# One block for the token mixing and the hedgehog attention, and another placing of statistics and yT inside the attention

## The chip, the cores and the metric

The kernel runs on one core of a Trainium2 chip. The metric is the device time of one execution in microseconds; the time of a kernel is the median of its runs.

## What is computed

Four sublayers on x of shape (8, 512, 256), each x = x + layernorm(f(layernorm(x))): a gated attention unit (GAU), a token mixing, a linear attention with hedgehog features (hh), and a mixture of experts. The change touches the second and the third:

```
# mixing, per batch: xr, xk = mixes of x and x shifted by one row
out = sigmoid(xr @ W_r.T) * (square(relu(xk @ W_k.T)) @ W_v.T)

# hedgehog attention: the 8 batches in a row form 8 sequences of 512, 16 heads of 16
q, k, v = split(x @ w_qkv.T)
p = z @ W_map.T + b;  feature(z) = concat(softmax(p), softmax(-p))      # z = q, k; 32 features a head
numer = einsum(q, cumsum(k v));  denom = max(einsum(q, cumsum(k)), 1e-6)
out = (numer / denom) @ w_out.T
```

## The kernel before

x stays in SBUF for the whole kernel, as 8 batches of 4 tiles (128 tokens x 256). Every engine runs its own instructions in the order written, and waits on semaphores. GAU and mixing share one block (`front`, L904); hh was a block of its own behind a barrier, and the experts follow in another.

**Mixing** works on a whole batch b at a time, 8 batches. TensorE: k products (L871), transposes of the next batch (L859), r products (L882), value products (L890). ACT: relu of k (L750), the shifted rows (L724), the normalisation of y of the batch before (L150 from L738), sigmoid (L760). DVE: the shifts (L786), statistics of the batch after next, the add to x (L805), y = r * kv (L796), statistics of y. POOL: the squares of k (L702, L705) and the roots and shifts of the two normalisations (L140, L146). `ahead_stats` and `ahead_root` make the statistics of batch 0 for hh.

**hh, opening.** POOL copies batch 0 to z (L1046) and fills constants (L1047 to L1049). DVE takes the mean off the rows of w_qk (L1299 to L1305). TensorE transposes z (L1332), multiplies the rows by the feature maps (L1452) and prepares w_v (L1458, L1460). ACT copies each result as its high part (fp32r) and DVE subtracts to get the low part (L1230); a product of split operands is three passes (L85 to L87). Then the first projection.

**hh, the tiles.** 32 tiles, number g = 4b + t. In one round TensorE does: feature transposes of g (L1352, into banks 0 and 1), projection and values of g+2 (L85 to L87), scores of g (L1358, L1363, into banks 4 to 7), transposes of yu of g-1 (L1370, bank 0), output product of g-2 (L1384, bank 1), in t=1 the transposes of x of the next batch (L1332), state product (L1426), attention product (L1431), transposes of y of g-1 (L1376, bank 1), new state (L1442). Since yT (transposed y) and o (output) both lie in bank 1 (`b_o`), the feature transposes wait for ACT's copy of yT, and the transposes of y for ACT's copy of o:

```python
                    if not (first and t < 2):
                        pe.wait_ge(y_ready, g - 1)
                        pe.wait_ge(yT_ready, g - 1)
                    trans_feat(par)
```

ACT in one round: qT and kT (L1121), v (L1130), two relus of scores (L1166), in t=2 and t=3 the normalisation of o of the batch before (L150), o (L1121), in t=1 the high part of xT, exp (L1135), yu, yT. In t=2 the normalisation waits for POOL's shift. DVE: totals of g+1 (L1249, L1252), projection of g+2 with its max and min (L1239, L1244, L1245), two masked scores (L1279), y = numer/denom (`divide`, L1257 to L1261); then in t=0 the statistics of x of the next batch (four BATCH_NORM_STATS2, L121, and seven operations of 128x4, L123 to L134), in t=1 the low part of xT and the same statistics of o of the batch before; then the state (L1293, L1296). POOL: features of g+1 (L1063), arguments of exp of g+2 (L1054, L1057), in t=0 the copy of x to z (L1075) and the add of batch b-2 (L1069), in t=1 and t=2 the roots.

Of the kernel before, what the change touches and what calls it, by code (L numbers as in the profile page):

```python
# [17 lines left out]
ALU = mybir.AluOpType  # L18
# [80 lines left out]
class Norm:  # L99
# [16 lines left out]
    def stats(self, nc, steps, tiles, var_ready, twice=False, minus=False):  # L116
# [3 lines left out]
        for t in range(len(tiles)):  # L120
            steps.did(nc.vector.bn_stats(self.st[:, t, :], tiles[t]))  # L121
# [527 lines left out]
def mix_layer(nc, s, w, space):  # L649
# [94 lines left out]
    def scalar(act):  # L744
        norm_z(act, 1)

        def body(b, first=False, second=False, last=False, end=False):
# [23 lines left out]
        norm_y(act, B - 1)  # L771
# [51 lines left out]
    def vector(dve, steps, affine, add):  # L823
# [10 lines left out]
        def body(b, last=False, end=False):  # L834
            if not end:
                shift(dve, 0, b + 1)
            if not (last or end):
                stats_z(steps, b + 2)
            if not end:
                dve.wait_ge(r_done, HALVES * b + HALVES)  # L840
                shift(dve, 1, b + 1)
# [21 lines left out]
    def tensor(pe, banks_free):  # L863
        pe.wait_ge(w_in, W_IN)

        def body(b, first=False, last=False):
# [31 lines left out]
        body(B - 1, last=True)  # L898

# [4 lines left out]
def front(nc, s, w):  # L904


    with ExitStack() as ctx:
# [11 lines left out]
        with ExitStack() as space:  # L919
            s.mix = mix_layer(nc, s, w, space)  # L920
        block = ctx.enter_context(nc.Block())
# [57 lines left out]
def hedgehog_layer(nc, s, w):  # L979
# [12 lines left out]
    with ExitStack() as ctx:  # L992
        sb = lambda n, shape, d=F32: ctx.enter_context(nc.sbuf_tensor("hh_" + n, shape, d))
        sem = lambda n: ctx.enter_context(nc.semaphore("hh_" + n))
        rows, maps, causal, bias, wo = early.rows, early.maps, early.causal, early.bias, early.wo
        later, ident4 = early.later, early.ident4
        row_sum, row_mean = sb("row_sum", [P, 2 * KC]), sb("row_mean", [P, 2 * KC, 1])
        off_mean = sb("off_mean", [P, P])
        wqk = Split(sb, "wqk", [P, KC, 2 * D], full=False)
        wv = Split(sb, "wv", [P, KC, D], full=False)  # L1000
        xT = Split(sb, "xT", [P, KC, T], full=False)
        z = s.z
        rs = sb("rs", [P, TT])
        bias_wide = sb("bias_wide", [P, 2, HEADS, HD])
        p = sb("p", [P, 2 * HEADS, HD])
        pmax, pmin = sb("pmax", [P, 2 * HEADS, 1]), sb("pmin", [P, 2 * HEADS, 1])
        ex = sb("ex", [P, 2 * HEADS, 2, HD])
        tot, rtot = sb("tot", [P, 4 * HEADS, 1]), sb("rtot", [P, 4 * HEADS, 1])
        feat = sb("feat", [P, 2, NF])
        v1 = sb("v1", [P, TT, HEADS, HW])  # L1010
        qT, kT = sb("qT", [P, FC * P]), sb("kT", [P, FC * P])
        att = sb("att", [P, HPC, FC, P])
        state = sb("state", [P, FC, HW])
        yu = sb("yu", [P, FC, P])
        den, rden = sb("den", [P, HEADS]), sb("rden", [P, HEADS, 1])
        y = sb("y", [P, HEADS, HD])
        yT = sb("yT", [P, KC, P])
        o = sb("o", [P, TT, D])
        zn = sb("zn", [P, TT, D])
        b_fq, b_fk, b_p, b_v, b_sc = bank[0], bank[1], bank[2], bank[3], bank[4:8]  # L1020
        b_yt, b_o, b_y, b_st = bank[0], bank[1], bank[4], bank[5]

        w_in, W_IN = early.loaded, early.LOADED
        fill, row_step, rows_ready, comp_done = sem("fill"), sem("row_step"), sem("rows_ready"), sem("comp_done")
        fvar_ready, frstd_ready, rs_ready = sem("fvar_ready"), sem("frstd_ready"), sem("rs_ready")
        rvar_ready, rrstd_ready, shift_ready = sem("rvar_ready"), sem("rrstd_ready"), sem("shift_ready")
        z_ready = sem("z_ready")
        xT_done, xT_high, xT_low = sem("xT_done"), sem("xT_high"), sem("xT_low")
        w_high, w_low = sem("w_high"), sem("w_low")
        p_done, v_done, p_ready, v_ready = sem("p_done"), sem("v_done"), sem("p_ready"), sem("v_ready")  # L1030
        max_ready, arg_ready, exp_ready = sem("max_ready"), sem("arg_ready"), sem("exp_ready")
        rtot_ready, feat_ready = sem("rtot_ready"), sem("feat_ready")
        fT_done, fT_ready, sc_done = sem("fT_done"), sem("fT_ready"), sem("sc_done")
        even_ready, odd_ready = sem("even_ready"), sem("odd_ready")
        yu_done, yu_ready, y_done, y_ready = sem("yu_done"), sem("yu_ready"), sem("y_done"), sem("y_ready")
        st_done, st_ready = sem("st_done"), sem("st_ready")
        yT_done, yT_ready = sem("yT_done"), sem("yT_ready")
        o_done, o_ready, zn_ready, x_ready = sem("o_done"), sem("o_ready"), sem("zn_ready"), sem("x_ready")
        NG = TT * B
        ST = TT - 1  # L1040

        block = ctx.enter_context(nc.Block())

        @block.gpsimd
        def _(pool):
            pool.tensor_copy(z[:, :], batch_of(x, 0)).then_inc(z_ready, 1)  # L1046
            pool.memset(off_mean[:, :], -1.0 / D).then_inc(fill, 1)  # L1047
            pool.memset(v1[:, :, :, HD:VW], 1.0).then_inc(fill, 1)
            pool.memset(v1[:, :, :, VW:HW], 0.0).then_inc(fill, 1)  # L1049

            def args(g):

                pool.wait_ge(max_ready, 2 * g + 1)
                pool.tensor_tensor(ex[:, :, 0, :], p[:, :, :], pmax[:, :, :].to_broadcast([P, 2 * HEADS, HD]),  # L1054
                                   ALU.subtract).then_inc(arg_ready, 1)
                pool.wait_ge(max_ready, 2 * g + 2)
                pool.tensor_tensor(ex[:, :, 1, :], pmin[:, :, :].to_broadcast([P, 2 * HEADS, HD]), p[:, :, :],  # L1057
                                   ALU.subtract).then_inc(arg_ready, 1)

            def share(g, par):  # L1060

                pool.wait_ge(rtot_ready, g + 1)
# [1146 lines left out]
```

## Time and profile before

| | |
|---|---|
| median of 3 runs | 1221.19 us (1218.24 to 1223.6) |
| the profiled execution | 1221.2 us, span 1219.4 us |
| GAU and mixing | 0 to 397 us |
| hh | 398 to 751 us |
| experts and end | from 752 us |
| busy share of the span | TensorE 81%, DVE 68%, ACT 43%, POOL 39% |

The profile is of one execution. Busy times are sums over an engine's instructions; matmuls are pipelined, so rows of matmuls overlap. A bracket at the end of a row of a timeline gives how long the engine was idle before the row, and who released it.

### The profile page before, as it was taken

What the parts mean: (1) busy time and instruction counts of PE and PEld (TensorE: products, weight loads), DVE (VectorE), ACT (ScalarE), POOL (GpSimd) and SP (SyncE); (2) the same over time, 40 slices, a digit from 0 to 9 for tenths busy, and PEclk for the clock granted to TensorE, in tenths of its full rate; (3) what the DMA queues carried; (4) which work ended last, traced back from release to release, by engine and by line L of the source; (5) the groups of instructions that cost most, each with busy time, mean ns of one, the idle gap of its engine ahead of it and who ended that gap; (6) DMA issues with size and microseconds to landing.
All of it is one profiled execution on the core that took longest, in us unless ns stands there. A gap on an engine that the chain in (4) does not pass through costs nothing. (4 is left out here: it accounts for less than half of the span.)

```text
span 1219.4 us, 23483 instructions
## 1 busy us (share of the span) xinstructions
PE 989.9 (81%) x8739; PEld 797.3 (65%) x8739; DVE 834.5 (68%) x2089; ACT 519.5 (43%) x937; POOL 478.7 (39%) x396
## 2 busy tenths in 40 slices
PE   5999999998897699988898883931399999999910
PEld 4666666676675577767776762930288888888810
DVE  5688888888987577867776764657566655556316
ACT  3333433444574255555555552210055444445314
POOL 1211222222333354554555443100526676665244
PEclk9999999999999799999999997555699999999965
DMA  8000000000000000000000001800324454553255
GB/s 280 28 1 0 0 0 0 0 1 1 1 0 1 1 2 2 2 2 0 0 0 0 0 2 51 276 16 0 123 68 103 76 118 111 111 104 57 24 114 194
DMA packets 51725, 56.97 MB, mean 47 GB/s; under 512 B 11347, under 2 KB 43604, under 8 KB 51668
## 3 DMA queue, kind: packets, MB, share of 16 engines
q1 hardware_dynamic: 37794, 37.97, 9.5%
q0 software_dynamic: 12288, 17.05, 8.7%
q10 hardware_dynamic: 1586, 1.19, 0.3%
q8 instruction: 37, 0.61, 0.2%
q14 instruction: 20, 0.16, 0.0%
HBM read 35.09 MB, written 21.10 MB: 46 GB/s over the span
## 5 line engine op out<-in xcount | busy, mean ns | idle before, releaser
L140 POOL TENSOR_TENSOR ln_rstd<-ln_var,ln_mhalf 128x4 f32<-128x4 f32 x72 | 78.1, 1086 | 303.2 <-DVE ln_var L134 303.2
L1642 POOL DMA_INDIRECT acc_dram<-moe_o,moe_mine x64 | 107.5, 1679 | 111.6 <-ACT moe_o L1688 94.5
L1894 DVE TENSOR_TENSOR moe_h<-bank,moe_gate 128x512 f32<-128x512 f32 x64 | 44.2, 691 | 99.4 <-PE bank L87 99.4
L1063 POOL TENSOR_TENSOR hh_feat<-hh_ex,hh_rtot 128x1024 f32<-128x1024 f32 x32 | 62.0, 1939 | 122.2 <-DVE hh_rtot L1252 122.2
L1633 POOL DMA_INDIRECT moe_got<-z_dram,moe_mine x64 | 71.3, 1113 | 96.6 <-DVE moe_mine L1859 77.4
L85 PE MATMUL bank<-moe_rh,moe_wl 128*128 128x512 f32 x256 | 101.8, 398 | 1.5 <-issue 1.5
L86 PE MATMUL bank<-moe_rl,moe_wh 128*128 128x512 f32 x256 | 100.3, 392 | 0.0
L87 PE MATMUL bank<-moe_rh,moe_wh 128*128 128x512 f32 x256 | 100.2, 391 | 0.0
L1698 ACT ACTIVATE moe_gate<-bank 128x512 f32<-128x512 f32 x64 | 38.3, 598 | 84.5 <-PE bank L87 84.5
L85 PE MATMUL bank<-moe_wh,moe_hl 128*128 128x256 f32 x256 | 72.9, 285 | 0.0
L87 PE MATMUL bank<-moe_wh,moe_hh 128*128 128x256 f32 x256 | 72.4, 283 | 0.0
L86 PE MATMUL bank<-moe_wl,moe_hh 128*128 128x256 f32 x256 | 72.4, 283 | 0.0
L1352 PE MATMUL bank<-ident,hh_feat 128*128 128x128 f32 x256 | 37.8, 295 | 22.6 <-ACT hh_yT L1121 17.1
L85 PEld LDWEIGHTS bank<-moe_rh,moe_wl 128*128 128x128 f32 x256 | 48.5, 189 | 11.7 <-issue 1.8
L87 PEld LDWEIGHTS bank<-moe_rh,moe_wh 128*128 128x128 f32 x256 | 48.3, 189 | 10.3
L86 PEld LDWEIGHTS bank<-moe_rl,moe_wh 128*128 128x128 f32 x256 | 48.5, 189 | 9.5
L121 DVE BATCH_NORM_STATS2 ln_stats<-x 128x6 f32 (+1 forms) x128 | 44.7, 411 | 11.3 <-PEq L992 6.3
L1166 ACT ACTIVATE hh_att<-bank 128x512 f32<-128x512 f32 x64 | 34.7, 596 | 36.9 <-PE bank L1363 36.9
L86 PEld LDWEIGHTS bank<-moe_wl,moe_hh 128*128 128x128 f32 x256 | 49.1, 192 | 0.3
L1054 POOL TENSOR_TENSOR hh_ex<-hh_p,hh_pmax 128x512 f32<-128x512 f32 x32 | 33.9, 1060 | 39.1 <-DVE hh_pmax L1244 37.0
L85 PEld LDWEIGHTS bank<-moe_wh,moe_hl 128*128 128x128 f32 x256 | 49.0, 192 | 0.3
L87 PEld LDWEIGHTS bank<-moe_wh,moe_hh 128*128 128x128 f32 x256 | 49.0, 192 | 0.0
(279 smaller groups left out, 2964.1 us busy)
## 6 DMA issues: line engine op xcount, KB each, us to landing
moe_raw<-in_w SPq DMA_DIRECT2D x24, 512.0 KB, 4.8
x<-in_x SPq DMA_DIRECT2D x8, 512.0 KB, 12.1
z_dram<-moe_o SPq DMA_DIRECT2D x8, 512.0 KB, 4.3
acc_dram<-moe_zeros SPq DMA_DIRECT2D x8, 512.0 KB, 4.9
cl_y<-acc_dram SPq DMA_DIRECT2D x8, 512.0 KB, 4.8
out<-cl_y SPq DMA_DIRECT2D x8, 512.0 KB, 3.2
moe_got<-z_dram,moe_mine POOLq DMA_INDIRECT x64, 2.8
acc_dram<-moe_o,moe_mine POOLq DMA_INDIRECT x64, 3.9
```

Source lines behind the costliest of these rows:

```text
L85: nc.tensor.matmul(out, sl, mh, start=first, stop=False)
L86: nc.tensor.matmul(out, sh, ml, start=False, stop=False)
L87: return nc.tensor.matmul(out, sh, mh, start=False, stop=last)
L121: steps.did(nc.vector.bn_stats(self.st[:, t, :], tiles[t]))
L140: pool.tensor_tensor(self.rstd[:, :], self.var[:, :], self.mhalf[:, :], ALU.pow).then_inc(rstd_ready, 1)
L1063: pool.tensor_tensor(feat[:, par, :].rearrange("p (h e) -> p h e", e=HD), ex[:, :, :, :].rearrange("p h s e -> p (h s) e"), rtot[:, :, :]. ...
L1166: nc.scalar.activation(att[:, r, :, :], b_sc[r][:, :].rearrange("p (c i) -> p c i", c=FC), ACT.Relu).then_inc(odd_ready, 1)
L1352: mm = nc.tensor.transpose((b_fq, b_fk)[i][:, c * P:(c + 1) * P], feat[:, par, f:f + P], ident[:, :])
L1633: pool.indirect_dma_start(got[:, e % 2, j, :], None, s.z_dram, rows_of(e, j))\
L1642: pool.indirect_dma_start(s.acc_dram, rows_of(e, j), o[:, j, :], None, compute_op=ALU.add)\
L1698: nc.scalar.activation(gate[:, q % 2, :], bank[2 + q % 2][:, :], ACT.Silu).then_inc(gate_ready, 1)
L1894: nc.vector.tensor_tensor(h[:, q % 2, :], bank[4 + q % 2][:, :], gate[:, q % 2, :], ALU.mult)\
```

## The change

- hh becomes a program inside the block of GAU and mixing; the barrier between them goes, and hh's semaphores are cleared at the block's end.
- Moved ahead of batch 6 of the mixing: POOL's fills and the root of batch 0 (`fill_pool`, `ahead_root`), DVE's statistics of batch 0 (`ahead_stats`) and the work on rows (`rows_vector`). Moved into batch 7: POOL's copy of batch 0 to z (`open_pool`), TensorE's transposes of it (`open_tensor`, ahead of the r products, into banks 0 and 1) and the weights (`weights_tensor`, between r and value products, into banks 2, 3 and 4), ACT's high parts and DVE's low parts. The statistics, the root, the normalisation and the add of y of batch 7 go between hh's first projections, exps and features.
- Statistics are taken tile by tile: in tile t one BATCH_NORM_STATS2 of tile t of batch b+2 (`front_tile`) and one of o of tile g-2 (`rest_tile`); the seven small operations stay in t=0 and t=1.
- yT goes to bank 6 (`b_turned`, one of the score banks). The feature transposes wait for o of g-3 and no longer for yT; the scores wait for the low part of yT of g-2; the transposes of y no longer wait for o.
- The output product has split operands: w_out is split once (`wo`), ACT copies yT as its high part and DVE subtracts to get the low part (`low_yT`, between totals and projection), and the product is three passes for each half of the depth.

```diff
+    def tile_stats(self, nc, steps, tile, t):
+        steps.did(nc.vector.bn_stats(self.st[:, t, :], tile))
...
         with pool.Fori(1, B - 2) as b:
             body(b)
+        s.hh.fill_pool(pool)
+        s.norm.ahead_root(pool, s, 2)
         body(B - 2, last=True)
+        pool.wait_ge(zT_done, KC * B)
+        s.hh.open_pool(pool)
         body(B - 1, last=True)
-        s.norm.ahead_root(pool, s, 2)
-        root_y(pool, B - 1)
+        s.hh.gpsimd(pool, lambda: root_y(pool, B - 1), lambda: pool.wait_ge(sum_ready, B))
...
+            else:
+                s.hh.open_scalar(act)
             if not first:
                 norm_y(act, b - 1, second)
...
         steps.loop(1, B - 2, body, 2 * Norm.STATS_STEPS)
+        s.norm.ahead_stats(nc, s, steps)
+        s.hh.rows_vector(dve)
         body(B - 2, last=True)
-        s.norm.ahead_stats(nc, s, steps)
-        body(B - 1, end=True)
-        rest(dve, B - 1)
+        rest(dve, B - 2)
+        s.hh.open_vector(dve)
+        gate(dve, B - 1)
+        s.hh.vector(dve, lambda: stats_y(dve, steps, B - 1), lambda: rest(dve, B - 1))
...
             if not last:
                 trans_z(pe, b + 1)
+            else:
+                s.hh.open_tensor(pe)
...
+            if last:
+                pe.wait_ge(k_ready, KC * B)
+                s.hh.weights_tensor(pe, lambda: pe.wait_ge(r_ready, HALVES * B - 1))
             pe.wait_ge(y_ready, HALVES * b)
...
# hh, POOL's opening
+        args(0)
+        mix_root()
+        pool.wait_ge(fill, 3)
+        share(0, 0)
+        pool.wait_ge(feat_ready, 1)
+        args(1)
+        mix_done()
...
# hh, DVE
+        def low_yT(g):
+            dve.wait_ge(yT_high, g + 1)
+            nc.vector.tensor_tensor(yT.low[:, :, :], b_turned[:, 0:D].rearrange("p (k i) -> p k i", k=KC),
+                                    yT.high[:, :, :].bitcast(F32), ALU.subtract).then_inc(yT_low, 1)
...
                 if not (last and t == TT - 1):
                     totals(g + 1)
+                if not (first and t < 2):
+                    low_yT(g - 2)
...
-                    if t == 0 and not last:
-                        front_stats(b + 1)
+                if t == 0 and not last:
+                    nm.whole_stats(nc, steps, fvar_ready)
                 if t == 1 and not last:
                     low_xT(dve, b + 1, (b_p, b_v))
-                    if t == 1 and not first:
-                        rest_stats(b - 1)
+                if not (near or last):
+                    front_tile(b + 2, t)
+                if not (first and t < 2):
+                    rest_tile(g - 2, (t - 2) % TT)
...
+        project(0, 0)
+        mix_stats()
+        totals(0)
+        dve.wait_ge(arg_ready, 2)
+        project(1, 1)
+        mix_rest()
+        for t in range(TT):
+            front_tile(1, t)
...
# hh, TensorE
-                    if not (first and t < 2):
-                        pe.wait_ge(y_ready, g - 1)
-                        pe.wait_ge(yT_ready, g - 1)
+                if not (first and t < 2):
+                    pe.wait_ge(y_ready, g - 1)
+                if not (first and t < 3):
+                    pe.wait_ge(o_ready, g - 2)
                 trans_feat(par)
...
+                if not (first and t < 2):
+                    pe.wait_ge(yT_low, g - 1)
                 scores()
...
-                        if not (first and t == 1):
-                            pe.wait_ge(o_ready, g - 1)
                         trans_y(g - 1)
...
-                    last = nc.tensor.matmul(b_o[:, D:2 * D], yT[:, k, :], wo[:, k, :], start=k == 0, stop=k == KC - 1)
+                last = product(nc, b_o[:, D:2 * D], yT.parts(k), wo.parts(k), k == 0, k == KC - 1)
```

## Rows read from the trace of the kernel before

**Rows 1.** The page: its span, and TensorE's granted clock in 40 slices.

```profile
span 1219.4 us, 23483 instructions
...
PEclk9999999999999799999999997555699999999965
```

**Rows 2.** Waits in hh, 430 to 720 us: who for whom, us, times, longest.

```profile
PE bank L1352 <- ACT hh_yT L1121: 16.4, 28, 1.0
```

**Rows 3.** Timeline of TensorE at the seam: start, us, engine, line, operation.

```profile
375.38 3.62 PE L890 MATMUL bank<-mix_wv,mix_kaT 128*128 128x256 f32 x16
...
399.55 1.94 PE L1332 MATMUL bank<-ident,z 128*128 128x128 f32 x8 [10.21 <-POOL z L1046]
...
401.84 3.78 PE L1452 MATMUL bank<-hh_maps,hh_rows 128*128 128x128 f32 x16 [0.35 <-DVE hh_rows L1303]
...
409.88 0.50 PE L85 MATMUL bank<-hh_wqk_high,hh_xT_low 128*128 128x512 f32 x1 [1.41 <-DVE hh_wv_low L1230]
...
420.39 1.97 PE L1352 MATMUL bank<-ident,hh_feat 128*128 128x128 f32 x8 [5.52 <-POOL hh_feat L1063]
```

**Rows 4.** Timeline of DVE at the seam.

```profile
369.85 1.41 DVE L121 BATCH_NORM_STATS2 ln_stats<-mix_y 128x6 f32<-128x256 f32 x4
...
372.12 0.17 DVE L134 TENSOR_SCALAR ln_var<-ln_v 128x4 f32<-128x4 f32 x1
...
398.38 1.22 DVE L1299 TENSOR_REDUCE hh_row_sum<-hh_rows 128x4 f32<-128x1024 f32 x1 [1.11 <-PEq L945]
```

**Rows 5.** Timeline of POOL at the seam.

```profile
370.35 1.04 POOL L702 TENSOR_TENSOR mix_kaT<-mix_kT 128x512 f32<-128x512 f32 x1 [2.83 <-ACT mix_kT L750]
```

**Rows 6.** Timeline of TensorE in hh.

```profile
458.82 1.06 PE L1352 MATMUL bank<-ident,hh_feat 128*128 128x128 f32 x8 [0.71 <-ACT hh_yT L1121]
...
568.27 0.44 PE L1376 MATMUL bank<-ident,hh_y 128*128 128x128 f32 x2 [1.28 <-ACT hh_o L1121]
...
570.06 1.94 PE L1352 MATMUL bank<-ident,hh_feat 128*128 128x128 f32 x8 [0.97 <-ACT hh_yT L1121]
...
580.96 1.06 PE L1352 MATMUL bank<-ident,hh_feat 128*128 128x128 f32 x8 [0.72 <-ACT hh_yT L1121]
...
583.24 0.28 PE L85 MATMUL bank<-hh_wv_high,hh_xT_low 128*128 128x256 f32 x1
...
583.95 0.60 PE L1358 MATMUL bank<-hh_ident,hh_later 128*128 128x512 bf16 x2
...
586.08 1.03 PE L1384 MATMUL bank<-hh_wo,hh_yT 128*128 128x256 f32 x4
...
589.39 1.06 PE L1352 MATMUL bank<-ident,hh_feat 128*128 128x128 f32 x8 [0.41 <-ACT hh_yT L1121]
...
599.58 1.06 PE L1352 MATMUL bank<-ident,hh_feat 128*128 128x128 f32 x8 [0.32 <-ACT hh_yT L1121]
...
611.42 1.06 PE L1352 MATMUL bank<-ident,hh_feat 128*128 128x128 f32 x8 [0.97 <-ACT hh_yT L1121]
...
703.70 1.06 PE L1352 MATMUL bank<-ident,hh_feat 128*128 128x128 f32 x8 [0.71 <-ACT hh_yT L1121]
```

**Rows 7.** Timeline of DVE in one tile, t=0 of batch 4.

```profile
585.73 1.29 DVE L1279 TENSOR_TENSOR hh_att<-bank,hh_causal 128x512 f32<-128x512 f32 x2 [0.23 <-PE bank L1363]
...
587.42 0.43 DVE L1261 TENSOR_TENSOR hh_y<-bank,hh_rden 128x256 f32<-128x256 f32 x1
...
587.76 1.39 DVE L121 BATCH_NORM_STATS2 ln_stats<-x 128x6 f32 x4
...
589.19 1.22 DVE L123 TENSOR_TENSOR ln_dif<-ln_stats 128x4 f32<-128x4 f32 x1
...
591.39 1.21 DVE L1249 TENSOR_REDUCE hh_tot<-hh_ex 128x64 f32<-128x1024 f32 x1
```

**Rows 8.** Timeline of POOL in the same tile.

```profile
588.01 2.38 POOL L1069 TENSOR_TENSOR x<-x,hh_zn 128x1024 f32 x1
```

**Rows 9.** Timeline of ACT in t=2 of batch 3.

```profile
567.85 0.36 ACT L1121 ACTIVATE hh_o<-bank 128x256 f32<-128x256 f32 x1
```

More of the change, by code:

```diff
@@ L832, in vector, with body @@
         stats_y(dve, steps, 0)
[L834 to L837, printed above, removed]
+        def body(b, last=False):
+            shift(dve, 0, b + 1)
+            if not last:
                 stats_z(steps, b + 2)
-            if not end:
-                dve.wait_ge(r_done, HALVES * b + HALVES)
-                shift(dve, 1, b + 1)
+            dve.wait_ge(r_done, HALVES * b + HALVES)
+            shift(dve, 1, b + 1)
             rest(dve, b - 1)
@@ L920, in front @@
             s.mix = mix_layer(nc, s, w, space)
+            s.hh = hedgehog_layer(nc, s, w, space)
         block = ctx.enter_context(nc.Block())
@@ new lines, in hedgehog_layer @@
+    sb = lambda n, shape, d=F32: space.enter_context(nc.sbuf_tensor("hh_" + n, shape, d))
+    sem = s.sem_in("hh_")
+    rows, maps, causal, bias = early.rows, early.maps, early.causal, early.bias
+    later, ident4 = early.later, early.ident4
+    row_sum, row_mean = sb("row_sum", [P, 2 * KC]), sb("row_mean", [P, 2 * KC, 1])
+    off_mean = sb("off_mean", [P, P])
+    wqk = Split(sb, "wqk", [P, KC, 2 * D], full=False)
+    wv = Split(sb, "wv", [P, KC, D], full=False)
+    xT = Split(sb, "xT", [P, KC, T], full=False)
@@ new lines, in trans_x, with open_tensor, weights_tensor @@
+    def trans_x(pe, b, banks):
+        pe.wait_ge(z_ready, b + 1)
+        for k in range(KC):
+            for t in range(TT):
+                last = nc.tensor.transpose(banks[k][:, t * P:(t + 1) * P],
+                                           z[:, t * D + k * P:t * D + (k + 1) * P], ident[:, :])
+            last.then_inc(xT_done, 1)
+    def open_tensor(pe):
+        pe.wait_ge(w_in, W_IN)
+        trans_x(pe, 0, b_xT)
+    def weights_tensor(pe, bank_read):
+        pe.wait_ge(rows_ready, 1)
+        for k in range(KC):
+            for m in range(2 * KC):
+                mm = nc.tensor.matmul(b_wqk[k][:, m * P:(m + 1) * P], rows[:, m, k * P:(k + 1) * P],
+                                      maps[:, m // KC, :], start=True, stop=True)
+            mm.then_inc(comp_done, 1)
+        pe.wait_ge(fill, 3)
+        bank_read()
+        for k in range(KC):
+            out_k = b_wv[:, k * D:(k + 1) * D]
+            nc.tensor.matmul(out_k, ident[:, :], early.wv[:, k, :], start=True, stop=False)
+            for j in range(KC):
+                mm = nc.tensor.matmul(out_k, off_mean[:, :], early.wv[:, j, :], start=False, stop=j == KC - 1)
+        mm.then_inc(comp_done, 1)
@@ L1461, in _ @@
-            mm.then_inc(comp_done, 1)
-            pe.wait_ge(w_low, 1 + KC)
-            pe.wait_ge(xT_low, KC)
-            project(0)
-            values(0)
-            pe.wait_ge(p_ready, 1)
-            project(1)
-            pe.wait_ge(v_ready, 1)
-            values(1)
-            body(0, first=True)
-            body(1, second=True)
-            with pe.Fori(2, B - 1) as b:
-                body(b)
-            body(B - 1, last=True)
-            out(NG - 2)
-            trans_yu(NG - 1)
@@ L1477, in _ @@
-            pe.wait_ge(o_ready, NG - 1)
-            trans_y(NG - 1)
-            out(NG - 1)
+                            rows_r = slice(r * HW, (r + 1) * HW)
+                            nc.tensor.matmul(b_y[rows_r, c * P:(c + 1) * P], state[rows_r, c, :],
+                                             qT[rows_r, c * P:(c + 1) * P], start=c == 0, stop=False)
+                pe.wait_ge(odd_ready, (HPC - SHOWN) * (g + 1))
+                for c in range(FC):
+                    for r in range(HPC):
+                        mm = nc.tensor.matmul(b_y[r * HW:(r + 1) * HW, c * P:(c + 1) * P],
+                                              v1[:, t, HPC * c + r, :], att[:, r, c, :],
+                                              start=t == 0 and c == 0, stop=c == FC - 1)
@@ new lines, in body @@
+                mm.then_inc(yu_done, 1)
+                if not (first and t == 0):
+                    trans_y(g - 1)
+                if t < ST:
+                    for c in range(FC):
+                        for r in range(HPC):
+                            mm = nc.tensor.matmul(b_st[r * HW:(r + 1) * HW, c * HW:(c + 1) * HW],
+                                                  feat[:, par, QW + c * P + r * HW:QW + c * P + (r + 1) * HW],
+                                                  v1[:, t, HPC * c + r, :], start=True, stop=True)
+                    mm.then_inc(st_done, 1)
@@ new lines, in tensor @@
+        pe.wait_ge(w_low, 1 + KC)
+        pe.wait_ge(wo_low, 1)
+        pe.wait_ge(xT_low, KC)
+        project(0)
+        values(0)
+        pe.wait_ge(p_ready, 1)
+        project(1)
+        pe.wait_ge(v_ready, 1)
+        values(1)
+        mix_banks_read()
+        body(0, first=True)
+        body(1, second=True)
+        with pe.Fori(2, B - 1) as b:
+            body(b)
+        body(B - 1, last=True)
+        out(NG - 2)
+        trans_yu(NG - 1)
+        trans_y(NG - 1)
+        pe.wait_ge(o_ready, NG - 1)
```

787 lines of the change are left out of this document (377 added, 410 removed).

## The prediction

> **What bounds the kernel now.** The profiled execution took 1221.2 us, with a span of 1219.4 us; the median of the three runs shown is 1221.19 us, so the sums below are made against 1221.2 and hold for the median as they stand. A measurement of this kernel tells a change from none at about 0.5%, here 6 us.
>
> I read the page first: TensorE runs at nearly its full clock for most of the span, with a dip where the mixing ends and hedgehog (hh) begins, and a deep one ahead of the experts [rows 1]. The change touches 362 to 752 us only. In the timeline of TensorE I looked for the seam: after the last mixing product TensorE stands 10.21 us for hh's first transposes, makes the weights at half clock, projects the first rows from 409.88, and stands again 5.52 us for the first features. The first steady work is at 420.39 [rows 3]. Then the list of waits inside hh, which says how full TensorE is there: in 290 us its feature transposes wait 16.4 us in 28 tiles for ACT's copy of yT [rows 2]. Last one batch of four tiles, engine by engine. Tile t starts with the feature transposes of L1352: t=0 at 580.96, t=1 at 589.39, t=2 at 599.58, t=3 at 611.42 [rows 6], so the tiles take 8.4, 10.2 and 11.8 us, and t=3 9.4. From batch 1 (458.82) to batch 7 (703.70) [rows 6] six batches took 244.9 us, 40.8 each: 39.84 in the batch from 580.96, and 41.4 to 41.5 in four of the six. The difference is the clock: L1352 takes 1.94 us for 8 transposes at 570.06 and 1.06 at 580.96 [rows 6], half against full, and that happens after the waits 1.28 and 0.97 ahead of it [rows 6]. So hh is bound by TensorE, but DVE is close behind.
>
> **The seam.** What moves ahead: DVE's statistics of batch 0 and the four operations on rows, POOL's fills and root, all in front of batch 6 of the mixing; TensorE's first transposes, weights and all their copies into batch 7. The barrier goes.
>
> Cost first, because every queue it moves past is in order. DVE ends batch 5 at 372.28; statistics of a batch are 2.43 us (369.85 to 372.28) [rows 4], so POOL can take its root at 374.8. POOL's first square of batch 6, which ran at 370.35 for 1.04 [rows 5], now stands behind that root: root to 375.8, square 376.9, root and shift of y 1.2, second square to 379.4. The value product that began at 375.38 [rows 3] waits for it: +4.0. After such a stand the clock will be at half for a while (as at 570.06 and 399.55); from L1352's two prices, 1.5 to 2 us, taken as 1.6. DVE meanwhile works on rows (1.22 for the sum [rows 4], as much for the subtraction, which has the same size, and under 1 for two small ones) to about 378, and gives the shift of batch 7 at 379.4, 4.4 us late, still before TensorE is done with the value product. So TensorE's order is: value product 3.45, k of batch 7 3.45, first transposes 0.9, r 3.45, weights, value product 3.45 (16 matmuls each are 3.62 with the tail [rows 3]). The weights took 3.78 us at half clock for their first part [rows 3]; at full 1.8, and 2.6 for the Wv part: 4.4. Sum 19.1, and some 0.3 for waits: 379.4 + 1.6 + 19.4 = 400.4, where before it was 409.88. ACT's and DVE's splits of the weights end at about 398, under that last value product; if that cover were gone they would add 2. From there the chain is as before (projection, max, args, exp, totals, share): 409.88 to 420.39 is 10.5 us [rows 3], while DVE's statistics of y of batch 7 and POOL's root fall in its gaps (0.2 more). First features at 411.1: **-9.3**. Bounds: -13 if POOL's squares find a gap, -3 if DVE and POOL hold each other up in batch 6.
>
> **The split output product.** Six single-pass matmuls of 256 columns instead of four passes: the values have that very form, 583.24 to 583.95, 0.71 us for six; the old one is 1.03 [rows 6]. But in t=0, 2 and 3 TensorE then waits for DVE's masked scores anyway (1.29 us once the scores are there [rows 7], 1.5 with both hand-overs, against 0.5 + 0.7 of cover), so the saving counts only in t=1, 0.15. It costs DVE one subtraction of 128x256 out of PSUM a tile, 0.43 by hh_y [rows 7], which has to be done before the scores can start, since yT now lies in one of their banks.
>
> **y in its own bank.** trans_y no longer waits for o, nor the feature transposes for yT. t=0 and t=1 lose 0.4 and 0.3, t=3 0.7. In t=2 o is late because ACT holds it behind the normalisation (o at 567.85 [rows 9]); the 1.28 before trans_y goes, but the feature transposes of t=3 now wait for that same copy, to about 568.35 instead of 570.06: -1.7.
>
> **Spread statistics.** Four statistics of rows (1.39) leave t=0 and four leave t=1; every tile gets two (0.72). In t=0 the row shows more: the statistics ran 587.76 to 589.15, and the next operation, ln_dif, 128x4, took 1.22 us instead of 0.17 [rows 7], until 590.4; POOL's add of x ran from 588.01 for 2.38, to 590.39 [rows 8]. The same in all five batches from 2 to 6 (1.20 to 1.22). So the four statistics lay in the shadow of POOL's add: without them ln_dif starts at 587.9 and still ends at 590.4, and DVE reaches the totals 0.72 later than 591.39 [rows 7], not 0.7 earlier.
> The Trainium skill says so too (SBUF — State Buffer, Who interferes with whom): a DVE instruction with two SBUF inputs contends with a GpSimd instruction that reads SBUF, and the loser blocks for the whole instruction. By that rule, the trace agrees; without it the totals would start 0.7 us earlier.
>
> One batch from 2 to 6, from the start of t=0. Statistics end 10.27, two tiles 11.0, state 11.2, totals 12.9, low part of yT 13.35, projection, max and min 15.35, masked scores 16.65. TensorE: t=1 begins at 8.0 and would be at its scores at 11.0; it waits for the low part to 13.45, scores to 15.1, 0.5 + 0.7 + 0.87 of other work to 17.15, 2.0 + 0.75 to the start of t=2 at 19.9 (18.62 before). DVE: divide, two low parts of xT, two statistics and the rest 20.7, totals 22.6, low part 23.05, projection from 23.4, masked scores to 26.7; TensorE is through at 29.7; POOL's args, root, shift, ACT's two normalisations and o give 29.95 for t=3 (30.46 before). t=3 is 8.6. Sum **38.55**, against 39.84 at full clock. The stand at the scores of t=1, 2.4 us, may itself take the clock down: three periods of five, as I take it, at 1.5: 38.55 x 5 + 4 = 197 against 205.6 (41.45, 41.36, 39.84, 41.43, 41.47): **-9**. Batch 1 has no add on POOL: the statistics do come early, 36.45 against 39.33: **-2.9**. Batch 0 **-1.4** (two waits of 0.7), batch 7 **-1.5** (four small waits). The end: the low part of the last two tiles +0.8, shorter products -0.4, three statistics ahead of the end -1.05, the barrier that clears the semaphores +0.7 (1.07 at the old seam, 0.36 here): about **+0.3** with the cover lost.
> Sum: -9.3 - 1.4 - 2.9 - 9 - 1.5 + 0.3 = -23.8: **1197 us**.
>
> **The rivals.**
> *DVE gets through beside POOL's add* (0.20). Then statistics end at 8.9, t=2 starts at 18.5, t=3 at 28.45, the period is 37.05 and no stand over 1 us is left: 5 x 37.05 = 185.3, -20.3 instead of -9: 1186. For it: POOL's copy of z and its add are two instructions, and DVE may get between them. Against: DVE's seven small operations are 1.0 us with gaps, and the next one would be caught.
> *The clock falls in every batch, at the new stand* (0.18). Half clock under scores, yT, output and transposes of x lengthens t=1 by 2.5: 41.05 x 5 = 205.3, nothing won there: 1206. For it: 10.21, 5.52 and 1.28 + 0.97 of standing all ended in half clock; against: the stands of 0.72 and less did not [rows 6].
> *The seam gives nothing* (0.12): DVE's and POOL's extra work in front of batch 6 delays two batches by what the missing barrier saves. 1221.2 - 14.5 = 1207. For it: the squares stand behind a root that waits for DVE. Against: TensorE's work between is only 19.4 us, and it stood 15.7.
> *The scores wait for the low part of yT in every tile* (0.08), the slower side. ACT copies yT last in a tile, after exp and yu; DVE's subtraction stands behind its totals, which wait for exp. I have 2.99 us from the feature transposes to the scores, of which 2.5 are used. If it is late by 1.2 in each of 30 tiles: +36, 1233; it decides from 0.8 a tile. Against: in t=0 and t=3 DVE has 2 to 3 us of idle time there.
> The likeliest, as summed: 0.42.
>
> **How the numbers follow.** Range 1184 to 1212: from the first rival's 1186 to a little above the two at 1206 and 1207, which leaves out the slower one and the mixtures beyond. The likeliest alone: 1190 to 1203. Faster by over 0.5% (under 1215): all but the last rival and what the second and third make together, 0.84; within 0.5% 0.08, slower 0.08.
>
> **What would show it.** First feature transposes at 411 (right) or 417 and more (seam failed); a stand of 3 to 4 us ahead of the value product of batch 6; the last mixing products at full clock with the weights between them. In hh: no wait for ACT's yT ahead of L1352 and none for o ahead of trans_y, but one for o at t=3; a wait of the scores for DVE's low part in t=1 of some 2 us; ln_dif in t=0 at 2.5 us instead of 1.22 in batches 2 to 6. ln_dif at 0.17 there would make the first rival right, waits at the scores in all four tiles the last.

## The result and the profile after

The changed kernel takes 1210.68 us (1209.88 to 1211.18, five runs) against 1221.19 us before: ratio 0.9917, interval 0.9901 to 0.9933. It is faster by 10.5 us, 0.8%, where 24 were forecast; the range ended at 1212 and held the time, but the size is less than half of what the sum gave.

The page of the kernel after, the two lines that answer to [rows 1]:

```profile
span 1208.9 us, 23595 instructions
...
PEclk9999999999998899999999995555699999999965
```

The dip of the clock at the seam is weaker: over the two slices there the granted clock was 0.83 before (365.8 to 426.8 us) and is 0.89 now (362.7 to 423.1 us). Where the forecast gain did not come is told by the starts of the feature transposes (L1352 before, L1435 after). The table gives the length of each tile of batch 3, and of the five batches 2 to 6 together, worked out from the timelines of TensorE:

| | t=0 | t=1 | t=2 | t=3 | batches 2 to 6 |
|---|---|---|---|---|---|
| before | 8.4 | 10.2 | 11.8 | 10.9 | 205.5 |
| forecast | 8.0 | 11.9 | 10.05 | 8.6 | 197 |
| after | 8.0 | 11.8 | 12.3 | 8.6 | 201.5 |

Three tiles of four are as the forecast has them. t=2 is not, by 2.2 us in this batch. It is 12.4, 12.3, 12.1, 11.9 and 10.7 us in batches 2 to 6, where the sum had 10.05.

**The seam.** TensorE after, to be held against [rows 3] (this execution runs 0.4 us later than that of before by the end of batch 5 of the mixing):

```profile
379.88 6.44 PE L909 MATMUL bank<-mix_wv,mix_kaT 128*128 128x256 f32 x16 [3.95 <-POOL mix_kaT L713]
386.15 3.60 PE L885 MATMUL bank<-mix_xkT,mix_wk 128*128 128x512 f32 x8
...
393.92 1.95 PE L1406 MATMUL bank<-hh_maps,hh_rows 128*128 128x128 f32 x16
...
398.29 3.62 PE L909 MATMUL bank<-mix_wv,mix_kaT 128*128 128x256 f32 x16
401.56 0.59 PE L85 MATMUL bank<-hh_wqk_high,hh_xT_low 128*128 128x512 f32 x1
...
412.58 1.94 PE L1435 MATMUL bank<-ident,hh_feat 128*128 128x128 f32 x8 [5.62 <-POOL hh_feat L1100]
```

and POOL in the same stretch, against [rows 5]:

```profile
375.20 1.01 POOL L148 TENSOR_TENSOR ln_rstd<-ln_var,ln_mhalf 128x4 f32<-128x4 f32 x1 [6.01 <-DVE ln_var L142]
376.18 1.04 POOL L710 TENSOR_TENSOR mix_kaT<-mix_kT 128x512 f32<-128x512 f32 x1
...
378.52 1.22 POOL L713 TENSOR_TENSOR mix_kaT<-mix_kT 128x512 f32<-128x512 f32 x1
```

POOL's two squares of batch 6 (L710 and L713) stand behind the root at 375.20, and TensorE stands 3.95 us for the second, as forecast (4.0). The value product (L909) then takes 6.3 us to the next product instead of 3.45: the half clock costs 2.8 and not 1.6. From there everything follows closely, the weights at full clock in 1.78 and 2.6 us; the first projection starts at 401.56 (400.4 forecast), the first features at 412.58 (411.1). Of the 9.3 us forecast 7.8 came, or 8.2 if the 0.4 us are taken off.

**Inside hh.** The waits from 420 to 715 us; where [rows 2] had 28 waits of the feature transposes for ACT's copy of yT, there are none. The longest of TensorE and DVE that took their place, and above them a new one of ACT:

```profile
ACT hh_v L1169 <- DVE hh_rs L1254: 19.4, 7, 2.9
...
PE bank L1512 <- DVE hh_att L1348: 15.7, 16, 2.2
PE bank L1441 <- DVE hh_yT_low L1300: 12.7, 6, 2.3
...
DVE ln_stats L126 <- ACT hh_o L1158: 12.2, 7, 2.3
```

L1441 is the start of the scores, L1512 the state product behind the masked scores. The first line is ACT's copy of v, which waits seven times for DVE's copy of rs (L1254); ACT has no such line in the list of before. It points at the operation that the rest of this section is about. TensorE in batch 3:

```profile
530.68 1.04 PE L1435 MATMUL bank<-ident,hh_feat 128*128 128x128 f32 x8
...
538.63 1.09 PE L1435 MATMUL bank<-ident,hh_feat 128*128 128x128 f32 x8
...
544.09 0.38 PE L1441 MATMUL bank<-hh_ident,hh_later 128*128 128x512 bf16 x1 [2.26 <-DVE hh_yT_low L1300]
...
550.45 1.09 PE L1435 MATMUL bank<-ident,hh_feat 128*128 128x128 f32 x8
...
558.62 1.12 PE L1512 MATMUL bank<-hh_qT,hh_state 32*32 32x128 f32 x32 [2.12 <-DVE hh_att L1348]
559.68 1.94 PE L1517 MATMUL bank<-hh_att,hh_v 128*32 128x128 f32 x32
...
562.75 1.16 PE L1435 MATMUL bank<-ident,hh_feat 128*128 128x128 f32 x8
```

The second row is t=1, the third its scores, which stood 2.26 us for the low part of yT; 550.45 is t=2, which stands 2.12 us ahead of the state product and then does the attention product (L1517) in 1.94 us instead of 1.08. DVE at the same places:

```profile
537.47 0.31 DVE L131 TENSOR_TENSOR ln_dif<-ln_stats 128x4 f32<-128x4 f32 x1
537.71 0.15 DVE L132 TENSOR_TENSOR ln_sum<-ln_stats 128x4 f32<-128x4 f32 x1
537.78 2.35 DVE L133 TENSOR_TENSOR ln_cv<-ln_stats 128x4 f32<-128x4 f32 x1
...
541.65 1.21 DVE L1316 TENSOR_REDUCE hh_tot<-hh_ex 128x64 f32<-128x1024 f32 x1
...
552.40 0.55 DVE L1319 RECIPROCAL hh_rtot<-hh_tot 128x64 f32<-128x64 f32 x1
552.87 0.36 DVE L1300 TENSOR_TENSOR hh_yT_low<-bank,hh_yT_high 128x256 fp32r<-128x256 f32 x1
553.15 1.84 DVE L1254 COPY hh_rs<-ln_rstd 128x4 f32<-128x4 f32 x1
```

and POOL:

```profile
536.72 1.04 POOL L1112 COPY z<-x 128x1024 f32 x1
537.73 2.38 POOL L1106 TENSOR_TENSOR x<-x,hh_zn 128x1024 f32 x1
...
553.03 1.94 POOL L1100 TENSOR_TENSOR hh_feat<-hh_ex,hh_rtot 128x1024 f32<-128x1024 f32 x1 [4.35 <-DVE hh_rtot L1319]
```

The first three rows of DVE are the statistics of t=0. With the four statistics gone from in front, the small operations start at 537.47. The first ends with POOL's copy of z (0.31 us for 0.17), the second takes its usual 0.15 as POOL's add begins, the third is caught by the add and takes 2.35 us instead of 0.16. The totals start at 541.65, 10.97 us into the batch, where they started 10.43 into it before [rows 6, 7]. The last three rows are t=2: reciprocal of the totals, low part of yT, and the copy of rstd to rs, 128x4, which takes 1.84 us here. It comes 0.1 us after POOL has begun its feature operation (553.03, 1.94 us) and ends with it. In the kernel before it took 0.10 us and was over when POOL began, here in t=2 of batch 4:

```profile
602.54 0.10 DVE L1221 COPY hh_rs<-ln_rstd 128x4 f32<-128x4 f32 x1
602.71 1.94 POOL L1063 TENSOR_TENSOR hh_feat<-hh_ex,hh_rtot 128x1024 f32<-128x1024 f32 x1 [4.29 <-DVE hh_rtot L1252]
```

From the copy of rs a chain runs on: the projection waits for it, the masked scores for the projection, TensorE for the masked scores.

### The profile page after: what moved, and what is told of

It reads as the page before. It is cut to its first block and busy times, and to the rows that moved or that the text cites. A ratio compares the mean times of both kernels' runs of the same rounds, so it can differ in the third digit from the quotient of the medians.

```text
span 1208.9 us, 23595 instructions
## 1 busy us (share of the span) xinstructions
PE 980.1 (81%) x8771; PEld 799.1 (66%) x8803; DVE 865.8 (72%) x2122; ACT 518.3 (43%) x938; POOL 479.8 (40%) x396
## 5 line engine op out<-in xcount | busy, mean ns | idle before, releaser
L126 DVE BATCH_NORM_STATS2 ln_stats<-x 128x6 f32 (+1 forms) x128 | 46.4, 413 | 12.3 <-PEq L971 7.3
L1766 ACT ACTIVATE moe_o<-bank 128x512 f32<-128x512 f32 x32 | 19.1, 598 | 65.3 <-PE bank L87 65.3
```

Of the source, the lines that this page charges most:

```text
L126: steps.did(nc.vector.bn_stats(self.st[:, t, :], tile))
```

## The experiments

Every kernel ran beside the kernel before, whose median was 1221.0 to 1221.5 us in the three sets; a gain over the changed kernel is the difference to its 1210.68 us. Three theories stood at the start. A: t=2 loses because the subtraction for yT pushed DVE's copy of rs behind POOL's feature operation, and the stand that follows takes the clock down. B: DVE has simply too much to do. C, for t=1: DVE's small statistics are held by POOL's add, so spreading them gains nothing there.

**The copy of rs ahead of the subtraction.**

```diff
                 if not (last and t == TT - 1):
                     totals(g + 1)
+                if t == 2 and not last:
+                    dve.wait_ge(v_ready, g + 2)
+                    dve.wait_ge(frstd_ready, b + 1)
+                    hold_rstd()
                 if not (first and t < 2):
                     low_yT(g - 2)
                 if not (last and t >= TT - 2):
                     if t == 2:
-                        dve.wait_ge(v_ready, g + 2)
-                        dve.wait_ge(frstd_ready, b + 1)
-                        hold_rstd()
                         dve.wait_ge(rs_ready, b + 2)
```

> The changed kernel with one DVE operation moved: in t=2 the copy of rstd to rs (128x4) stands again right behind the reciprocal of the totals, ahead of the subtraction for yT. Theory A (the copy is caught behind POOL's feature operation: 1.84 us against 0.11, and the stand at the state product that follows takes TensorE's clock down): the copy takes 0.1 to 0.2 us, the wait of 2.1 us ahead of the state product in t=2 falls under 0.7, t=2 is 10.2 us instead of 12.4 in batches 2 to 6, and the kernel takes 1197 us. Theory B (DVE is simply full in t=1 and t=2, 1.1 us more work a tile): t=2 loses no more than 0.5 us a batch, 1207 or more.

1195.23 us, ratio 0.9788 (0.977 to 0.9806): 15.5 us less than the changed kernel, for one operation of 0.1 us moved by one place. t=2 is 9.6 us. DVE, reciprocal, copy, low part:

```profile
546.05 0.55 DVE L1319 RECIPROCAL hh_rtot<-hh_tot 128x64 f32<-128x64 f32 x1
546.52 0.11 DVE L1254 COPY hh_rs<-ln_rstd 128x4 f32<-128x4 f32 x1
546.54 0.42 DVE L1300 TENSOR_TENSOR hh_yT_low<-bank,hh_yT_high 128x256 fp32r<-128x256 f32 x1
```

Theory A holds; B would have left t=2 as it was. (t=1 of batch 2 is the exception in this execution: 13.4 us, at a clock of 0.87.)

**The same copy by ACT, the order of DVE kept.**

```diff
# DVE, t == 2
-                        dve.wait_ge(v_ready, g + 2)
-                        dve.wait_ge(frstd_ready, b + 1)
-                        hold_rstd()
                         dve.wait_ge(rs_ready, b + 2)
# ACT, t == 2
+                        act.wait_ge(frstd_ready, b + 1)
+                        act.wait_ge(p_ready, g + 2)
+                        act.wait_ge(v_ready, g + 2)
+                        copy(rs[:, :], nm.rstd[:, :], rs_ready)
                         act.wait_ge(rs_ready, b + 2)
```

> The changed kernel with the order of DVE kept, but the copy of rs (128x4) made by ACT instead of DVE; DVE's projection of t=2 waits for it. Theory A (DVE's copy is caught because it goes by the path that POOL's feature operation holds; ACT has a path of its own): ACT's copy takes 0.2 to 0.3 us while POOL's operation runs, and the kernel comes to that of the moved copy, 1194 to 1197. Rival (any access to rstd or rs waits for POOL's operation, or the copy is only late in DVE's order): ACT's copy takes over 1 us or t=2 stays at 12, 1208 or more.

1193.55 us, ratio 0.9774 (0.9753 to 0.9794). The copy in this kernel, by ACT (number of times, then ns least, median, most), and below it DVE's in the changed kernel:

```profile
L1158 ACT ACTIVATE hh_rs<-ln_rstd x7: 206/208/208, 433.7 to 658.2; 128x4 f32<-128x4 f32 x7
```

```profile
L1254 DVE COPY hh_rs<-ln_rstd x8: 164/1844/1909, 394.9 to 674.6; 128x4 f32<-128x4 f32 x8
```

ACT's copy ends 0.35 to 0.8 us before POOL's feature operation begins, all seven times (in batch 3 at 544.92, POOL at 545.63). So this run does not test whether ACT's copy would be held; it shows that an early enough copy cures t=2. That DVE's copy is held by POOL's operation is shown by the changed kernel's own rows, where the seven copies inside hh's batches take 1.84 to 1.91 us and end when POOL's operation ends, and by the run before, where it takes 0.1. The rival of the expectation, that any access to rstd or rs waits for POOL, does not fit ln_cv, which touches neither and is held in the same way by POOL's add.

**POOL's add after DVE's statistics.**

```diff
                 if t == 0 and not (first or second):
+                    if not last:
+                        pool.wait_ge(fvar_ready, b + 1)
                     rest_add(b - 2)
```

> The changed kernel with POOL's add of x in t=0 held until DVE's statistics of the next batch are done. Theory A (the spread statistics gain nothing because one of DVE's small operations waits for POOL's add, 2.35 us against 0.16): the small operation takes 0.16, t=0's statistics end 2 us earlier, the wait of 2.26 us at the scores of t=1 falls under 1, t=1 is 10.2 us instead of 11.8 in batches 2 to 6: 1.6 x 5 = 8, 1203 us. Rival: POOL's add moves into the way of its own feature operation for t=2, 1.2 us later, and what DVE gains POOL loses: 1209 to 1212.

1195.66 us, ratio 0.979 (0.9772 to 0.9808): 15.0 us less, where 8 were expected. POOL in t=0 of batch 3, copy of z, add, features:

```profile
534.76 1.04 POOL L1112 COPY z<-x 128x1024 f32 x1
536.93 2.39 POOL L1106 TENSOR_TENSOR x<-x,hh_zn 128x1024 f32 x1 [1.13 <-DVE ln_var L142]
539.35 1.94 POOL L1100 TENSOR_TENSOR hh_feat<-hh_ex,hh_rtot 128x1024 f32<-128x1024 f32 x1
```

The add waits 1.13 us and starts when the statistics have ended; ln_cv takes 0.15 us, t=1 is 9.6 us (11.8 in the changed kernel, 10.2 expected), and theory C holds. That is 10.6 us in batches 2 to 6 of the profiled execution. The rest of the gain is mostly in t=2, which was not touched: 11.2 us in three batches, though the copy of rs still takes 1.84. The granted clock of t=2, in this kernel's batches 3 and 2 (the last figures of a row are PEclk, share of DMA, GB/s):

```profile
546.30:557.50 11.20, 8.82 (x170) 7.19 (x162) 8.84 (x19) 4.25 (x10) 5.17 (x5) 1.00 0.00 0
507.80:520.20 12.40, 10.20 (x174) 8.36 (x163) 9.20 (x19) 5.46 (x11) 5.17 (x5) 0.86 0.01 3
```

and in batch 3 of the changed kernel:

```profile
550.50:562.70 12.20, 10.01 (x164) 7.98 (x162) 9.13 (x18) 5.25 (x11) 5.18 (x5) 0.87 0.00 0
```

With the stand at the scores of t=1 gone, TensorE keeps 2.4 GHz through the stand of t=2 in batches 3 to 6. In batches 1 and 2 it doesn't (0.86 in both), and the tile is 12.5 and 12.4 us long. So of t=2's loss against 9.6 us, 1.6 is the copy and, where the clock falls, up to 1.2 the clock.

**POOL's root behind batch 6.**

```diff
-        s.norm.ahead_root(pool, s, 2)
         body(B - 2, last=True)
+        s.norm.ahead_root(pool, s, 2)
         pool.wait_ge(zT_done, KC * B)
```

> The changed kernel with POOL's root of batch 0 moved behind batch 6 of the mixing. Theory A (the value product of batch 6 stood 3.95 us for POOL's squares, which stood behind that root, and then ran at half clock, 6.3 us for 3.45): the stand goes, the product takes 3.45 and the whole seam is 5 to 6.5 us shorter: 1205 us. Rival: DVE's work ahead of batch 6 delays the next shift by 5 to 6 us anyway, and TensorE stands as long one product later: 1209 to 1211.

1207.21 us, ratio 0.9893 (0.9865 to 0.992): 3.5 us less by the medians, half-way between the two. The four runs are 1204.4, 1205.3, 1209.1 and 1210.0 us and the interval overlaps that of the changed kernel, so the size of the gain is uncertain. The profiled execution is the one of 1205.3; its first features start at 408.41, 4.2 us earlier. The value product of batch 6 and the next product:

```profile
376.12 3.62 PE L909 MATMUL bank<-mix_wv,mix_kaT 128*128 128x256 f32 x16
381.39 3.67 PE L885 MATMUL bank<-mix_xkT,mix_wk 128*128 128x512 f32 x8 [1.65 <-DVE mix_xkT L799]
```

The stand of 3.95 is gone, and 1.65 has come one product later, for DVE's shift, which stands behind the work on rows. No half clock follows it: the granted clock is 1.00 from 379 to 401 us. Both theories had a part.

**All three.** The three edits together.

> The three moves together. If each acts at its own place (t=2, t=1, seam) the gains add: 13 + 8 + 5.5, 1184 us. If TensorE's work is the floor (35.5 us a batch at full clock by its rows) part is lost: 1190. If they share one wait: 1197.

1178.66 us, ratio 0.9652 (0.9635 to 0.9668), 32.0 us under the changed kernel; singly they gave 15.5, 15.0 and 3.5. Batches 2 to 6 take 178.4 us, 35.7 each. One of them as a whole, at full clock and TensorE busy for 34.57 of 36 us:

```profile
516.00:552.00 36.00, 34.57 (x598) 28.60 (x595) 30.87 (x73) 22.02 (x43) 21.59 (x17) 1.00 0.00 0
```

**The seam alone.** The block and the openings as changed; in hh statistics together, yT in bank 1, plain product (the edits of the next three undone).

> The seam alone: one block, the openings moved, and inside hh everything as before the change (statistics together, yT in bank 1, plain output product). Read from the changed kernel's trace the seam gives 8.2 us and the barrier at the end costs 1.0: 1221 - 7 = 1214. Rival: without a barrier TensorE's longer unbroken work changes the clock in hh, and the batches take 41.4 all through or 39.4: 1209 to 1220.

1214.39 us (1213.21 to 1220.58), ratio 0.9961 (0.9935 to 0.9988), as expected: 6.8 us.

**The bank alone,** on the kernel before.

```diff
-    b_yt, b_o, b_y, b_st = bank[0], bank[1], bank[4], bank[5]
+    b_yt, b_o, b_y, b_st, b_turned = bank[0], bank[1], bank[4], bank[5], bank[6]
...
                         pe.wait_ge(y_ready, g - 1)
-                        pe.wait_ge(yT_ready, g - 1)
+                    if not (first and t < 3):
+                        pe.wait_ge(o_ready, g - 2)
                     trans_feat(par)
...
+                    if not (first and t < 2):
+                        pe.wait_ge(yT_ready, g - 1)
                     scores()
...
-                        if not (first and t == 1):
-                            pe.wait_ge(o_ready, g - 1)
                         trans_y(g - 1)
```

> The kernel before with one part alone: yT in bank 6, the waits at the feature transposes, the scores and the transposes of y as in the change; plain output product, statistics together. By the prediction's terms the stands at t=0 (0.4), t=1 (0.3), t=3 (0.7) and t=2 (1.7) go and with them the half clock in four of six batches (1.0 a batch): 3.1 to 4 us a batch, 1196 to 1201. Rival: DVE's statistics in t=1 hold t=2 back, and TensorE's stands only move to its wait for the masked scores: 1210 or more.

1196.36 us, ratio 0.98 (0.9783 to 0.9817): 24.8 us from a bank and the waits that went with it. Batches 2 to 6 take 186.3 us, 37.3 each, all at full clock. t=2 and t=3 of batch 3 start:

```profile
547.45 1.09 PE L1352 MATMUL bank<-ident,hh_feat 128*128 128x128 f32 x8
...
554.54 1.08 PE L1429 MATMUL bank<-hh_qT,hh_state 32*32 32x128 f32 x32 [0.89 <-DVE hh_att L1279]
...
557.99 1.06 PE L1352 MATMUL bank<-ident,hh_feat 128*128 128x128 f32 x8 [0.61 <-ACT hh_o L1121]
```

Of the 2.25 us ahead of t=3 [rows 6] 0.61 is left, the wait for o that the prediction named.

**The plain product in the changed kernel.**

```diff
-                if not (first and t < 2):
-                    low_yT(g - 2)
...
-            pe.wait_ge(yT_low, g + 1)
+            pe.wait_ge(yT_high, g + 1)
             for k in range(KC):
-                last = product(nc, b_o[:, D:2 * D], yT.parts(k), wo.parts(k), k == 0, k == KC - 1)
+                last = nc.tensor.matmul(b_o[:, D:2 * D], yT[:, k, :], wo[:, k, :], start=k == 0, stop=k == KC - 1)
```

> The changed kernel with the plain output product: no low part of yT or of w_out, so DVE has one operation of 0.36 us less a tile, the scores wait for ACT's copy alone, and the copy of rs follows the totals again. Theory A (most of what the split costs is that it pushed the copy of rs behind POOL's feature operation): as rs_first or a little better, 1192 to 1196. Rival (the split product's saving on TensorE, 0.15 to 0.3 a tile, counts): 1199 or more.

1187.92 us, ratio 0.9734 (0.9715 to 0.9753), better than expected: the split costs 22.8 us, of which 15.5 by the place of the copy. Of the rest 5 us are in t=1 of batches 2 to 6, 10.8 us against 11.8. The totals come as late as before (10.95 us into the batch), but the scores no longer wait for a low part behind them; TensorE does them meanwhile and stands 0.84 us at the state product instead of 2.26 at the scores:

```profile
538.17 1.07 PE L1497 MATMUL bank<-hh_qT,hh_state 32*32 32x128 f32 x32 [0.84 <-DVE hh_att L1335]
```

**The statistics together in the changed kernel** (four at a time in t=0 and t=1, as before).

```diff
                 if t == 0 and not last:
-                    nm.whole_stats(nc, steps, fvar_ready)
+                    nm.stats(nc, steps, [tile_of(x, b + 1, u) for u in range(TT)], fvar_ready)
...
-                if not (near or last):
-                    front_tile(b + 2, t)
-                if not (first and t < 2):
-                    rest_tile(g - 2, (t - 2) % TT)
+                if t == 1 and not first:
+                    rest_stats(b - 1)
```

> The changed kernel with the statistics together again in t=0 and t=1. Theory A (in t=0 the four statistics lie in the shadow of POOL's add, so spreading them gains nothing there and costs 0.72): t=1 shorter by up to 0.7 in batches 2 to 6, t=2 longer by at most as much, 1207 to 1211. Rival (spreading is what makes DVE early enough): 1214 or more.

1214.07 us, ratio 0.994 (0.9923 to 0.9957): spreading is worth 3.4 us here. That is outside what theory A gave and at the edge of the rival's 1214, though the rows of batches 2 to 6 are as theory A has them. None of the gain is in those batches, which take 201.5 us in both kernels; t=1 is 0.5 shorter (11.3), the rest is lost in t=2. DVE in t=0: four statistics, the operation behind them, the totals:

```profile
538.85 1.39 DVE L126 BATCH_NORM_STATS2 ln_stats<-x 128x6 f32 x4
540.27 1.22 DVE L131 TENSOR_TENSOR ln_dif<-ln_stats 128x4 f32<-128x4 f32 x1
...
542.48 1.21 DVE L1320 TENSOR_REDUCE hh_tot<-hh_ex 128x64 f32<-128x1024 f32 x1
```

This is the picture of [rows 7] again: with the four together ln_dif is held 1.22 us, spread out ln_cv is held 2.35. What differs is batch 1, where POOL has no add (37.5 us spread, 39.8 together), and the end, from the start of batch 7 to the experts (48.1 spread, 50.0 together).

**Bank, seam, spread statistics, plain product, add and root moved.**

> One block, yT in bank 6, spread statistics, plain output product, POOL's add held until the statistics are done, POOL's root behind batch 6 of the mixing. Against the changed kernel with plain product (1188): t=1 from 10.8 to 9.6 in five batches, -6, and the seam -3.5: 1178.5. Rival: with the copy of rs right behind the totals the split product costs nothing any more and even saves on TensorE; then this one is 1180 or more, slower than the kernel with all three moves and the split product (1178.7).

1178.5 us, ratio 0.9655 (0.9634 to 0.9677), as expected, and not to be told from the 1178.66 with the split product: once the copy of rs is back and POOL's add waits, the split product neither costs nor gains.

**The same with DVE's openings behind batch 6,** and POOL's root behind batch 7.

```diff
-        s.norm.ahead_stats(nc, s, steps)
-        s.hh.rows_vector(dve)
         body(B - 2, last=True)
+        s.norm.ahead_stats(nc, s, steps)
+        s.hh.rows_vector(dve)
```

> As best, and DVE's statistics of batch 0 and its work on rows put behind batch 6 of the mixing, POOL's root behind batch 7. If DVE's 6.5 us ahead of the last shift are what is left of the stand (1.65 us and half clock after it), 2 to 3 us less than best. Rival: the rows are then ready only when TensorE wants the weights, and the stand comes there instead: same as best within 1 us.

1179.32 us (1174.26 to 1179.85), ratio 0.9644 (0.9616 to 0.9672): the same. The rival holds; of what the expectation set out from, the half clock behind the 1.65 us is not in the trace of `root_later`. The best of these kernels are 42 us faster than the one before.

## Why the prediction was right or wrong

**The seam: right in its mechanism.** -9.3 forecast, -7.8 measured at the first features, with the stand at its place and of its length. The half clock behind it was put at 1.6 and was 2.8, a term too small.

**yT in its own bank: right, and larger than all else.** Its terms (0.4, 0.3, 0.7, 1.7 and the clock) make 3.1 to 4 us a batch; alone it gives 3.8 in batches 2 to 6.

**Spread statistics: right, by the rows.** The totals of t=1 came 0.54 us later (0.72 forecast), nothing was gained in batches 2 to 6, something in batch 1. The first rival, that DVE gets through beside POOL's add, is refuted in its own words: DVE does get in between POOL's two instructions, with one small operation or two, and the next is caught, as stood against it: ln_cv for 2.35 us, where the prediction had ln_dif for 2.5.

**Where it failed: the split output product, and the size of t=2.** The prediction costed the subtraction at 0.43 us on DVE (0.36 measured) and the wait of the scores in t=1 at 2.4 (2.26 measured), and went on: "totals 22.6, low part 23.05, projection from 23.4". Between the low part and the projection stands the copy of rs, for which that leaves 0.35 us. The copy had stood right behind the totals; the subtraction pushed it past the moment at which those same totals release POOL's feature operation. It is caught for 1.84 us in seven batches. The prediction had used exactly this mechanism for t=0, on the row where it could be seen, and did not ask of the operation that was moved which of POOL's instructions it would now meet. In the trace of before nothing showed it, because the copy got in just ahead. So the step that failed is the wait of the copy of rs behind POOL in t=2, a term put at nothing; it measured 1.7 us a batch on DVE, the tile took 12.3 us for 10.05, and the stand that it made took the clock down as well.

With the copy back in its old place the kernel takes 1195.2 us, 2 us below the sum of 1197.4. That the sum comes so close to it is in part luck: batches 2 to 6 then take 190.4 us where the sum had 196.6, while the end and the experts take 3.7 us more than it had.
The Trainium skill names copies apart (SBUF — State Buffer, Who interferes with whom): copy is among the operations of DVE that can take the port pair it shares with GpSimd, and "PE and ACT never wait on anyone". By the first, the trace agrees (1.84 us against 0.11). By the second, the trace agrees too: ACT's exp of 128x1024, which at 536.99 runs under POOL's copy of z and its add, takes 1.04 to 1.06 us in all 32 tiles. ACT's copy of rs, 0.21 us, never met POOL's feature operation and says nothing of it.

**The clock.** It was put down as 4 us in five batches, at the stand of t=1. It fell at the second stand, in t=2, in batches 2 to 5 (0.86 to 0.91 over the tile), which cost about 1.2 us each with what reached into t=3; in batch 6, where the stands were 1.93 and 1.58 us, it stayed at 1.00. That both stands have part in it is likely and not proven. With the second alone (`add_later`) the clock fell in t=2 of batches 1 and 2 and not of batches 3 to 6; with the first alone (`rs_first`, `rs_on_act`) it fell in t=1 of one batch out of ten.

**The remainder.** Against the sum: batches 2 to 6 +5.0 us (4.0 gained, 9 in the sum; 205.6 less 197 is 8.6, which the sum rounded up); batch 0 +2.9 (39.9 for 37.0: the copy of rs in its t=2, half clock in t=1); batch 1 +1.0; seam +1.5; batch 7 and the last products +0.9; the barrier, 1.35 us from the last add to the experts where 0.32 had been, +0.3 on what was put down. The experts, which are the same code, took 469.4 us in this execution and 467.7 in that of before, +1.7; over the profiled executions of all the kernels they vary from 467.7 to 470.4, for which no cause is shown. Together 13.3, which is the difference of 1197.4 and 1210.7.
Run singly, the bank (24.8 us), the seam (6.8), the spreading (3.4) and the split product (-22.8) add up to 12.2 us, where the whole gave 10.5.

Of the rivals none is what happened. The second had the clock fall in every batch at the stand of t=1; it fell in four of five, at the other stand. The third (the seam gives nothing) is refuted; of the last, the wait of the scores comes in t=1 alone.

## What to carry to other kernels

When an operation is put into an in-order queue, look at what it delays and at what else was released in the same moment: a copy of 128x4 cost 15 us here because it came 0.1 us after another engine's long instruction instead of 0.2 us before. Put the small operations of DVE that go by the path shared with POOL ahead of POOL's start, directly behind the result that also releases it, or let POOL's long add wait for them; 1.1 us of waiting on POOL gave 15 us. And run the parts of a change singly: this one held a part worth 25 us and a part that cost 23.

## What the runs showed of the hardware

- An operation of DVE that is held by POOL's does not show as idle time: the wait is inside its own duration (copy of rs 1.84 us for 0.11, ln_cv 2.35 for 0.16), so the list of waits has no line of DVE's for it, only ACT's 19.4 us for hh_rs. DVE's busy time rose from 834.5 to 865.8 us, of which 19 are this waiting and 12.5 the new subtractions. Find it by comparing the durations of one form.
- Where two instructions of POOL follow at once, small operations of DVE do get in: ln_dif (0.31 us) ended with POOL's copy of z, ln_sum (0.15) ran as the add began, and ln_cv was held to the add's end.
- Operations of DVE that read one operand from PSUM kept their durations beside POOL: the low part of yT, 0.36 us at 552.87, just ahead of and into POOL's feature operation, and 0.36 to 0.43 in all 32 tiles; the projection 0.65 to 0.75; a masked score 0.68 to 0.69.
- With a stand of TensorE of 2.26 us in t=1 and one of 2.12 in t=2 the granted clock of t=2 was 0.86 to 0.91 in four batches; with 1.93 and 1.58 it was 1.00. In `add_later` the second alone, 2.1 us, left it at 1.00 in batches 3 to 5 and was followed by 0.86 in batches 1 and 2.
